# Clearing a table earlier, turning keys amid a projection, and storing z from another engine

## The edit

The zeros buffer is five times as wide, so that each clearing transfer writes 14.5 KB pieces, not 2.9 KB. Eight of the 25 clearing transfers are issued in the first block, right behind the record store; the weight loads ahead of that store move to ScalarE's queue, behind x. The key computation on GpSimd ends with a signal of its own; TensorE turns keys and weights in the middle of the projection (after 8 of its tiles), into banks 1 and 3, which the projection leaves free. GpSimd fetches the items between the keys and the cells; VectorE takes the turned keys and splits the items ahead of the matches, and the cells behind them. ScalarE stores z after its last tile, and SyncE waits for that store at the end of the block.

```diff
-    with turns_of(eng, turns, chain, ways * per) as i:
+
+    def turn(i):
         for k in range(ways):
             for step, lead in steps:
                 step(i * ways + (k + lead), (k + lead) % ways, i + (k + lead) // ways)
+
+    if amid is None:
+        with turns_of(eng, turns, chain, ways * per) as i:
+            turn(i)
+    else:
+        at, between = amid
+        with eng.Fori(0, at) as i:
+            turn(i)
+        between()
+        with eng.Fori(at, turns) as i:
+            turn(i)
     for m in range(ways * turns, count):
         plain(m)
...
-def skewed(eng, count, ahead, behind, chain=None, per=0):
-
-    staggered(eng, count, ((ahead, 1), (behind, 0)), chain, per)
+def skewed(eng, count, ahead, behind, chain=None, per=0, amid=None):
+
+    staggered(eng, count, ((ahead, 1), (behind, 0)), chain, per, amid=amid)
...
+        first_scope = ExitStack()
+        zero = sb("zero", [128, NB * TN], F32, first_scope)
+        FIRST_ZEROS = 8
+        s_zero = nc.alloc_semaphore(name="back_zero")
+
+        def clear_back(sp, first, last):
+            for k in range(first, last):
+                sp.dma_start(back[k * (128 * NB * TN):(k + 1) * (128 * NB * TN), :].rearrange("(p r) o -> p (r o)", p=128),
+                             zero[:]).then_inc(s_zero, 16)
+
...
-                    with nc.allow_non_contiguous_dma(reason="a few hundred words"):
-                        for i, (W, a, heads) in enumerate(((W1.rearrange("h o i -> (h o) i"), a1, HEADS),
-                                                           (W2, a2.rearrange("(o n) -> o n", o=1), 1))):
-                            sp.dma_start(w_nat[i][:], W.rearrange("(k p) i -> p k i", p=128)).then_inc(s_w, 16)
-                            hid = D // heads
...
-                                            sp.dma_start(a_blk[i][lo - k * 128:hi - k * 128, k, half * heads + h:half * heads + h + 1],
-                                                         a[h:h + 1, half * hid + lo - h * hid:half * hid + hi - h * hid].rearrange("o n -> n o")).then_inc(s_w, 16)
-                                    sp.wait_ge(s_recd, 1)
+                    sp.wait_ge(s_recd, 1)
                     sp.dma_start(rec_dst.rearrange("(p j) f -> p j f", p=128), rec_d[:]).then_inc(s_rd, 16)
+                    sp.wait_ge(s_blank, 1)
+                    clear_back(sp, 0, FIRST_ZEROS)
                     sp.wait_ge(s_rd, 16)
...
                 @block.gpsimd
                 def _(pool):
+                    nc.gpsimd.memset(zero[:], 0.0).then_inc(s_blank, 1)
                     for t, pattern, per in ((part, [[0, 1]], 1), (col, [[1, 128]], 0), (item_no, [[1, IQ]], IQ)):
...
                     act.wait_ge(s_in, 240)
                     for lo, hi in ((0, 112), (112, TN)):
                         nc.scalar.dma_start(x_sb[lo:hi], x.rearrange("(t p) d -> p t d", p=TN)[lo:hi]).then_inc(s_x, 16)
+                    with nc.allow_non_contiguous_dma(reason="a few hundred words"):
+                        for i, (W, a, heads) in enumerate(((W1.rearrange("h o i -> (h o) i"), a1, HEADS),
+                                                           (W2, a2.rearrange("(o n) -> o n", o=1), 1))):
+                            nc.scalar.dma_start(w_nat[i][:], W.rearrange("(k p) i -> p k i", p=128)).then_inc(s_w, 16)
+                            hid = D // heads
...
+                                            nc.scalar.dma_start(a_blk[i][lo - k * 128:hi - k * 128, k, half * heads + h:half * heads + h + 1],
+                                                         a[h:h + 1, half * hid + lo - h * hid:half * hid + hi - h * hid].rearrange("o n -> n o")).then_inc(s_w, 16)
...
-            @block.vector
-            def _(dve):
+            def find(dve):
                 c = Chain(dve, s_c)
                 v = nc.vector
...
                 c(v.tensor_copy(tcol_i[:], tcol[:]))
                 dve.drain().then_inc(s_j, 1)
+
+            def split(dve):
+                c = Chain(dve, sem(name + "_c3"))
+                v = nc.vector
                 dve.wait_ge(s_rows, 16 * IQ)
 
                 c(v.scalar_tensor_tensor(loc[:], tcol[:].unsqueeze(2).to_broadcast([IP, IQ, CH]), -float(TN), key, ALU.mult, ALU.add))
...
-            @block.gpsimd
-            def _(pool):
+            def fetch(pool):
                 pool.wait_ge(s_j, 1)
                 for q in range(IQ):
                     nc.gpsimd.indirect_dma_start(rows[:, q, :], None, recs.rearrange("(c s) f -> c (s f)", s=CH),
                                                  bass.IndirectOffsetOnAxis(ap=jcol_i[:, q:q + 1], axis=0)).then_inc(s_rows, 16)
 
+            def spread_rows(pool):
                 pool.dma_start(tile_tab.rearrange("(p q) -> p q", q=IQ), tcol_i[:]).then_inc(s_t, 16)
                 pool.wait_ge(s_t, 16)
                 pool.dma_start(it["tiles"][:], tile_tab.rearrange("(o n) -> o n", o=1)).then_inc(s_tl, 16)
...
+            if keep is not None:
+                @block.scalar
+                def _(act):
+                    store(act, flow)
+
+                return flow
...
             @block.sync
             def _(sp):
-                if keep is not None:
-                    store(sp, flow)
-                    return
                 for b in range(2):
...
-            def store(sp, flow):
-                sp.wait_ge(flow.s_taken, NT + 2)
+            def store(act, flow):
+                act.wait_ge(flow.s_taken, NT + 2)
                 for lo, hi in ((0, 112), (112, TN)):
-                    sp.dma_start(table.rearrange("(t p) d -> p t d", p=TN)[lo:hi],
-                                 keep[lo:hi, :].rearrange("p (t d) -> p t d", d=D)).then_inc(flow.s_stored[0], 16)
-                sp.wait_ge(flow.s_stored[0], 32)
+                    nc.scalar.dma_start(table.rearrange("(t p) d -> p t d", p=TN)[lo:hi],
+                                        keep[lo:hi, :].rearrange("p (t d) -> p t d", d=D)).then_inc(flow.s_stored[0], 16)
             return store
...
                 c(g.tensor_copy(key_part[:, 2, :], br[:]))
-                floor(bt[:], bd[:], TN, 0.496)
+                pool.drain().then_inc(s_keys, 1)
+
+            def cells(pool):
+                c = Chain(pool, s_c2)
+                floor(c, bt[:], bd[:], TN, 0.496)
...
-                c(v.tensor_copy(*by_chunk(key_col, 0)))
-                c(v.tensor_copy(*by_chunk(back_w, 1)))
-                c(v.tensor_copy(*by_chunk(cell, 2)))
-                dve.sem_inc(s_ev, 1)
+                c(v.tensor_copy(*by_chunk(key_col, 1)))
+                c(v.tensor_copy(*by_chunk(back_w, 3)))
...
                 dve.sem_inc(s_ev, 1)
 
+            def cells_v(dve):
+                dve.wait_ge(s_tr2, 1)
+                nc.vector.tensor_copy(cell[:].rearrange("e (i q) -> e q i", q=4),
+                                      bank[1][:, 0:EC].rearrange("e (q i) -> e q i", q=4)).then_inc(s_ev, 1)
+                dve.wait_ge(s_ev, 2)
+
+            def by_part(t, b):
+                for q in range(4):
+                    nc.tensor.transpose(bank[b][:, q * BP:(q + 1) * BP], t[:, q, :], ident[0:BP, 0:BP])
+
             def tensor(pe):
-                def by_part(t, b):
-                    for q in range(4):
-                        nc.tensor.transpose(bank[b][:, q * BP:(q + 1) * BP], t[:, q, :], ident[0:BP, 0:BP])
-
+                pe.wait_ge(s_keys, 1)
+                by_part(chunks(bk), 1)
+                by_part(f[:, :, :, 3], 3)
+                pe.drain().then_inc(s_tr, 1)
+
+            def cells_t(pe):
+                pe.wait_ge(s_ev, 1)
                 pe.wait_ge(s_pre, 1)
-                by_part(chunks(bk), 0)
-                by_part(f[:, :, :, 3], 1)
-                by_part(chunks(ba), 2)
-                pe.drain().then_inc(s_tr, 1)
+                by_part(chunks(ba), 1)
+                pe.drain().then_inc(s_tr2, 1)
+
+            def taken(pe):
                 pe.wait_ge(s_ev, 2)
 
-            return firsts_out, vector, tensor
...
-            def all_vector(self, dve, ready):
+            def all_vector(self, dve):
                 for s in range(self.last - self.first):
...
                         last = self.mark(s, s % 2, k)
                     last.then_inc(self.s_match, 1)
+
+            def all_done(self, dve, ready):
                 self.finish(dve, 0)
                 dve.drain().then_inc(ready, 1)
...
-            zero = sb("zero", [128, NB * TN // 5], F32, scope)
-            held += [s_x, s_w]
+            held += [s_x, s_w, s_zero]
...
                 @block.sync
                 def _(sp):
-                    sp.wait_ge(s_blank, 1)
-                    for k in range(NT):
-                        sp.dma_start(back[k * (128 * NB * TN):(k + 1) * (128 * NB * TN), :].rearrange("(p a r) o -> p a (r o)", p=128, a=5),
-                                     zero[:].unsqueeze(1).to_broadcast([128, 5, NB * TN // 5])).then_inc(s_zero, 16)
-
-                @block.gpsimd
-                def _(pool):
```

(94 more changed lines are left out.)

## What the kernel has to compute

```python
x = x + attention(relu(layernorm(x)), W1, a1, W2, a2, src, dst)
...
z = jnp.einsum('ni,hoi->nho', h, W1)
e = _leaky(es[src] + ed[dst])
alpha = _segment_softmax(e, dst, n)
m = jax.ops.segment_sum(alpha[:, :, None] * z[src], dst, num_segments=n)
...
a_out = jax.ops.segment_sum(feat_out[dst] * ow[:, None], src, num_segments=N)
```

## Baseline

| | us |
|---|---|
| median of 3 runs | 2564.75 |
| lowest, highest | 2563.12, 2565.99 |
| profiled execution, its own time | 2575.25 |
| span of the profiled execution | 2572.8 |
| busy PE, DVE, POOL, ACT in it | 1896.3, 1564.3, 1664.2, 484.1 |

### Profiler output for the unedited kernel

One profiled execution on the slowest core, in us unless ns is written; L12 is line 12 of the kernel. 1 busy time (PEld: TensorE's weight loads), 2 busy tenths in 40 slices (PEclk: granted clock), 3 DMA queues, 4 the chain that ended last, 5 costly groups with the idle time before them and its releaser, 6 DMA issues. The chain is left out here.

```text
span 2572.8 us, 44175 instructions
## 1 busy us (share of the span) xinstructions
PE 1896.3 (74%) x9034; PEld 1222.4 (48%) x9035; DVE 1564.3 (61%) x5065; ACT 484.1 (19%) x1904; POOL 1664.2 (65%) x1762
## 2 busy tenths in 40 slices
PE   3674772666766765551889997876199999999985
PEld 2334661444444443551333333334177777777752
DVE  6467996777777775773555555555344444444456
ACT  2200002555555554000000000002000000100024
POOL 4307776777777767766777777767465656656532
PEclk9755555778777788555555556557599999999999
DMA  8997860333333331971333333330455555555423
GB/s 233 302 329 163 161 126 23 106 105 106 105 106 106 105 94 51 245 180 31 105 105 105 105 104 105 105 117 5 153 172 180 187 159 184 165 179 190 158 88 114
DMA packets 154182, 351.25 MB, mean 137 GB/s; under 512 B 40017, under 2 KB 60681, under 8 KB 150784
## 3 DMA queue, kind: packets, MB, share of 16 engines
q1 hardware_dynamic: 77392, 180.84, 24.1%
q0 software_dynamic: 73536, 166.29, 22.8%
q10 hardware_dynamic: 3154, 3.20, 0.6%
HBM read 283.37 MB, written 66.82 MB: 136 GB/s over the span
## 5 line engine op out<-in xcount | busy, mean ns | idle before, releaser
L1023 POOL DMA_INDIRECT ag_rowb<-z_tab,ag_ixb x832 | 789.9, 949 | 269.1 <-issue 223.8
L1133 DVE TENSOR_TENSOR acc<-acc,bank 125x261 f32 (+2 forms) x1248 | 526.7, 422 | 547.9 <-PE bank L1167 506.0
L1167 PE MATMUL bank<-ag_rowb,ag_selb 128*125 128x257 f32 (+1 forms) x1664 | 699.4, 519 | 162.1 <-DMA ag_rowb<-h_tab,ag_ixb 57.8
L1167 PEld LDWEIGHTS bank<-ag_rowb,ag_selb 128*125 128x125 f32 x1664 | 344.8, 238 | 511.3 <-DVE ag_selb L1113 283.6
L1023 POOL DMA_INDIRECT ag_rowb<-h_tab,ag_ixb x416 | 394.3, 948 | 236.4 <-PE bank L1167 123.9
L1423 POOL DMA_INDIRECT back<-stage_bw,stage_bp x392 | 402.7, 1027 | 134.0 <-issue 122.4
L1823 PE MATMUL bank<-hb,base_block 125*125 125x257 f32 (+1 forms) x1450 | 373.1, 380 | 0.0
L1171 PE MATMUL bank<-ag_scl,ag_selb 128*125 128x261 f32 x832 | 293.0, 505 | 55.9 <-ACT ag_scl L1043 23.1
L1823 PEld LDWEIGHTS bank<-hb,base_block 125*125 125x125 f32 (+1 forms) x1450 | 271.6, 187 | 44.4
L1171 PEld LDWEIGHTS bank<-ag_scl,ag_selb 128*125 128x125 f32 x832 | 192.8, 249 | 136.6 <-DVE ag_selb L1116 65.4
L874 PE MATMUL bank<-s_part,es_sel_o 125*128 125x100 bf16 (+1 forms) x2496 | 155.7, 234 | 138.1 <-DVE es_sel_o L852 50.8
(11 more groups left out here) (310 smaller groups left out, 1632.2 us busy)
## 6 DMA issues: line engine op xcount, KB each, us to landing
back<-zero SPq DMA_DIRECT2D x25, 1812.5 KB, 26.4
base_block<-back SPq DMA_DIRECT2D x25, 1812.5 KB, 8.4
es_rows_l<-row_local SPq DMA_DIRECT2D x104, 256.0 KB
es_rows_o<-row_other SPq DMA_DIRECT2D x104, 256.0 KB
ag_rowb<-z_tab,ag_ixb POOLq DMA_INDIRECT x832, 2.8
ag_rowb<-h_tab,ag_ixb POOLq DMA_INDIRECT x416, 4.0
back<-stage_bw,stage_bp POOLq DMA_INDIRECT x392
gate_tab<-base_res SPq DMA_DIRECT2D x25, 250.0 KB
```

Of the source, the lines that this page charges most:

```text
L1023: nc.gpsimd.indirect_dma_start(rows[:, k % RB, 0:D], None, table, bass.IndirectOffsetOnAxis(ap=ix[:, k:k + 1], axis=0)).then_inc(s_rows[k ...
L1133: nc.vector.tensor_tensor(o, o, bank[k % BANKS][0:TN, 0:W], ALU.add).then_inc(s_added, 1)
L1167: nc.tensor.matmul(o[:, 0:W], sel[:, k % RING, :], rows[:, k, 0:W], start=True, stop=True).then_inc(s_product, 1)
```

## A guess before measuring

The later start of VectorE's softmax and GpSimd's sending back, each about 227 us long, bounds the stage; with clearing done at 180 us it ends near 407 instead of 431 us, 24 less: 2540 us, range 2527 to 2602.

## Measured

About level: a run takes 0.27% more time than it did.

| | us |
|---|---|
| after, median of 11 runs (lowest to highest) | 2572.26 (2567.98 to 2575.17) |
| before, median of 11 runs on the same chip | 2564.75 (2561.72 to 2572.89) |
| ratio, 95% interval | 1.0027, [1.0017, 1.0038] |
| span of the profiled execution after (before) | 2568.5 (2572.8) |

A forecast was written before the change was run, and what follows sets the result against it.

The forecast's parts named there:

- the third block's start: Block that projects and matches: its start was left as before, while the clearing's first issue went from 35.19 to about 13 us.
- the shorter chain: VectorE's chain up to the softmax: its start was to move from 204.24 to near 162 us.
- counter-case: First block: x and fourteen weight loads compete with clearing; weights land near 100 us or later, kernel about 2600 us; slower 0.34.
- the other case: Stage through the first softmax: ends near 407 us instead of 431, 24 us less, nothing behind it changed; faster 0.60.
- The order of the chain: VectorE's softmax start: 22.0 us wait for SyncE and most of TensorE's 19.9 us wait for keys go.
- What sets the end: End of the first-softmax stage: VectorE's and GpSimd's chains both need about 227 us from their start, so the later start decides.
- The bandwidth: Clearing with x, record and z stores: 52 to 55 MB at some 320 GB/s end at 175 to 186 us.

## Review

### Why the prediction was wrong

**The main cause.** The change issued eight clearing transfers (14.8 MB) on SyncE's queue from 12.6 us on, while x was still on its way on ScalarE's queue, and put fourteen weight loads behind x. From 20 to 56 us each of the two queues passed 1,123 packets: 14.29 MB of the clearing in pieces of mostly 14.5 KB, and 1.14 MB of x in pieces of 1 KB. x, which was in by 30 us in the kernel before, was not in before 58 us; ScalarE was issuing weight loads until 61 us, and the block that projects and matches started at 64 us instead of 34. Without early clearing, and all else of the change kept, the kernel took 2551.36 us where the kernel before took 2579.21 (ratio 0.9897); with four early transfers instead of eight, 2560.75 against 2570.99 (0.9958). With the weight loads put back on SyncE, and the eight transfers behind them, it took 2544.85 against 2579.21 (0.9864): 34 us of gain that the order of the loads had used up. That last run changed two things, the place of the weights and the start of the clearing, whose first large piece passed only after 26 us instead of after 20, with 2,844 of x's 3,154 packets through instead of 1,621. The count for x says that the later start was needed; the two were not tested apart.

**The step that failed: the third block's start.** The prediction's sum let the block that projects and matches start when it did before, which puts the cost of early clearing for x and the weights at nothing; x only took its share of the bandwidth. That cost measured 30 us (64.4 against 34.5 us). GpSimd, which was to start sending back when the clearing had landed, near 180 us, started at 193.05 us, and what it waited for last was VectorE's matches. The delay used up what the shorter chain gained, and the forecast of 2540 met 2572. The prediction's counter-case had the right loads: x and the weights compete with the clearing, the weights land late, at 100 us or beyond, and the kernel loses 35 us. It had the size wrong, and the way in part: it priced the small loads at 6 to 13 us each, in series amid the clearing, but they were held up behind x, went out as the early clearing ended, and were in by about 66 us. That the prediction preferred the other case had no row behind it: none said that a load of thousands of 1 KB pieces would keep its share beside transfers that fill every DMA engine.

**The order of the chain: right, as a whole.** The prediction had the keys turned amid the projection, the items fetched early and z stored by ScalarE bring the softmax forward to 162 us. Without early clearing, with the third block starting at about the same time as before, the matches ended at 162.5 us against 177.7, and the softmax started at 167.8 against 204.2. What each of the steps gave was not tested. VectorE's wait of 22.0 us for SyncE fell to 0.7, but that does not show the worth of storing z from ScalarE: with larger clearing pieces as the only change, and z still stored by SyncE, it fell to 0.7 too.

**What sets the end: half right.** The prediction held that the softmax and GpSimd's sending need about the same from their starts, some 227 us, and that the later start counts. It had the sending done near 420 us in the kernel before; its last transfer was issued by 426.0 us. In all eight traces the next stage's first gather came 240.7 to 241.4 us after GpSimd's first copy (before 434.25 - 193.46, after 433.82 - 193.05, with the weights on SyncE 404.69 - 163.92). Sending back is the chain that ends last, also in the kernel before, where the softmax ended close to it. VectorE's 22 us were worth nothing by themselves.

**The bandwidth: wrong.** "Larger pieces save issue time, not bandwidth" is refuted: with 14.5 KB pieces as the only change to the kernel before, the DMA engines moved 418 GB/s from 64 to 100 us instead of 332. In the changed kernel the clearing that was to land at 175 to 186 us was no longer what GpSimd waited for at 193 us, and hardly any DMA moved after 164 us (2 GB/s until 180). With the weights on SyncE the rate was 423 GB/s from 64 to 100 us. The Trainium skill, "DMA: Bandwidth & Descriptors", section "Where 436 GB/s comes from", puts a ceiling of 435 GB/s on the side of SBUF and about 358 on the side of HBM, and says that the latter binds between the two, though it also has a measured 425 GB/s beside that. This traffic, nearly all of it stores from SBUF to HBM, at 418 and 423 GB/s, went past the latter and stayed under the former, and the measurement decides.

**How two queues share.** From 20 to 56 us, 1,123 packets of ScalarE's queue passed beside 1,123 of SyncE's, at 1 KB against 14.5 KB for most: by bytes, 1.14 MB beside 14.29. The same page of the Trainium skill, section "Queues, rings and completion order", says that each DMA engine takes turns between its queues, a packet of several descriptors at a time; the trace agrees in so far as the shares went by pieces and not by bytes, and does not show the size of a turn.

**What stays open.** The traces put the next stage's start 0.4 us earlier after the change than before, while the timed runs were 7.5 us slower on one chip and 4.4 us slower on another. The two traces are no even pair: the profiled execution of the kernel before took 2575.25 us, 10.5 more than its median in the comparison, and that of the kernel after 2570.41, 1.9 less than its median. The kernel before hangs on when its clearing lands (193.5 and 200.4 us in two traces, on which the next stage's start follows: 434.3 and 441.2 us); the changed kernel on the matches (433.8 and 433.5 us). Where the clearing runs faster the kernel before would win by some microseconds, but no trace of before shows such an execution, and the time behind the third block varied by itself, from 2134.7 to 2143.3 us over the eight traces (2568.5 - 433.8 and 2576.4 - 433.5 for the changed kernel alone, 2134.7 and 2142.9). So it is explained that nothing was gained; the sign of the last 0.2 to 0.3% is not.

### What to carry to other kernels

Before a bulk transfer is started earlier, look at which loads are still under way or will be issued meanwhile, in pieces of what size, on which queues, and what waits for them: filling idle DMA time ahead of loads in small pieces that gate a whole block moves the block, not the wait. Put the gating loads out first, and the filler behind them on the same queue, so that it starts when they, and small pieces on other queues, are mostly through; here that order turned +0.3% into -1.4%. And find by differences between traces which of two nearly equal chains sets the end: a long wait on the other one is worth nothing.

### What the runs showed of the hardware that was not expected

- Clearing from SBUF to DRAM in 14.5 KB pieces moved 418 GB/s from 64 to 100 us, in 2.9 KB pieces 332 GB/s, at the same place in the same kernel.
- Two queues with work shared the DMA engines by pieces: from 20 to 56 us each passed 1,123 packets, which was 14.29 MB for the one with 14.5 KB pieces and 1.14 MB for the one with 1 KB pieces.
- Other transfers paid for the large pieces: in the kernel before with 14.5 KB pieces the item edges were in at 104.2 us instead of 91.7, and VectorE waited 50.5 us for them instead of 33.2. For the edge table GpSimd waited 15.8 us, which is no clear difference from the 13.0 and 15.2 us in two traces of the kernel before.
- An engine's queue can stand for 20 to 25 us at one issue: a weight load behind x took 22.72 and 25.17 us to issue with eight clearing transfers on another engine's queue, 20.69 us with four, and 3.34 us with none. It went out before x was in, with 2,210, 2,265, 2,129 and 1,546 of x's 3,154 packets through; what holds and releases it is not shown.
